# Self-attention scores and values in 64x64 tiles, with more filler products and image products in two column groups

### What is the reference?

```python
x = x + cross_attention(layernorm(x), ctx)   # 16 heads of 64; 252 context rows and 4 image rows,
                                             # low-rank additions to Wq, Wk, Wv, Wo
# image rows: ipa_k = ipa_ctx @ Wk_ipa; ipa_v = ipa_ctx @ Wv_ipa; a softmax of their own
# self-attention over 64 rows, 16 heads of 64:
X = layernorm(x)
Q, K, V = X @ Wq + bq, X @ Wk, X @ Wv
R = X @ Wr + br                              # 10 coefficients per head
extra = einsum("bhtn,ntp->bhtp", R, D_ntT)   # relative positions
A = softmax(Q K^T / 8 + causal mask + extra) @ V
x = x + A @ Wproj + bproj
x = x + ffn(layernorm(x))                    # 256 -> 1024 -> 256, block-quantised to 3 bits, exact gelu
```

### What does the change do?

Queries, keys, scores and values of self-attention are computed per head and per sequence. `by_head` puts the two sequences in the two 64-row halves of the output (two column groups of TensorE), 64 columns each. Scores and values then use 64 rows and 64 columns of the array each, four such tiles next to each other, with no zeros in their operands, so the two memsets on GpSimd go. `bqT` is written in one VectorE operation per half instead of four, `bpT` in one ScalarE operation instead of two. The scores of both halves of the heads are one block, and so are the values of the first tile. The sum of scores and relative terms becomes two operations, one for each sequence. The image products of keys and values run next to each other in two column groups with 512 columns, and the keys are then transposed. The filler block before `keys(0)` grows from 8 to 16 products, and a new block of 5 stands in step 2.

```diff
-        b_bq = sb("b_bq", [P, PAIRS])
+        b_bq = sb("b_bq", [P, H])
...
-        bqbd = sb("bqbd", [P, PAIRS, TB, 2, T])
-        bkT = sb("bkT", [P, PAIRS, P])
+        bqT = sb("bqT", [P, H, T])
+        sb("b_space", [P, H * T])
+        bkT = sb("bkT", [P, H, T])
...
-        b_s_bank, b_pt_bank, b_pv_bank = [[t7, t6], bank[2:4]], [[t7, t7], bank[0:2]], [[t6, t6], bank[4:6]]
+        b_s_bank, b_pt_bank, b_pv_bank = [turn, bank[2:4]], [[t7, t6], bank[0:2]], [[turn, turn], [bank[4:6], bank[2:4]]]
...
-                pool.memset(bqbd[:], 0.0).then_inc(S["bqbd_zero"], 1)
-                pool.memset(bpT[:], 0.0).then_inc(S["bpT_zero"], 1)
...
             def bpt_copy(t, h):
 
                 act.wait_ge(S["bpt_full"], 2 * t + h + 1)
-                if t == 0 and h == 0:
-                    act.wait_ge(S["bpT_zero"], 1)
-
-                wait(act, S["bpv_full"], 2 * t + h)
+
+                wait(act, S["bpv_full"], t)
+                act.activation(bpT[h][:], b_pt_bank[t][h][:].rearrange("p (h n) -> p h n", h=G), ACT.Copy).then_inc(S["bpt_done"], 1)
+
+            def b_first_output():
+                act.wait_ge(S["bpv_full"], 1)
                 for b in range(TB):
-                    src = b_pt_bank[t][h][b * T:(b + 1) * T].rearrange("p (h n) -> p h n", h=G)
-                    act.activation(bpT[b * T:(b + 1) * T, :, b, :], src, ACT.Copy).then_inc(S["bpt_done"], 1)
-
-            def b_output(t, h):
-                act.wait_ge(S["bpv_full"], 2 * t + h + 1)
-
-                wait(act, S["wp_full"], t)
-                act.activation(b_oT[:, G * h:G * h + G], b_pv_bank[t][h][:].rearrange("p (h b n) -> p h b n", h=G, b=TB),
-                               ACT.Copy).then_inc(S["bo_done"], 1)
+                    act.activation(b_oT[:, :, b, :], b_pv_bank[0][0][b][:].rearrange("p (h n) -> p h n", n=T), ACT.Copy).then_inc(S["bo_done"], 1)
+
+            def b_second_output(h):
+                act.wait_ge(S["bpv_full"], 2 + h)
+                act.wait_ge(S["wp_full"], 1)
+                for b in range(TB):
+                    m = act.activation(b_oT[:, G * h:G * h + G, b, :], b_pv_bank[1][h][b][:, 0:G * T].rearrange("p (h n) -> p h n", n=T), ACT.Copy)
+                m.then_inc(S["bo_done"], 1)
...
-                wait(dve, S["bs_full"], 2 * t)
-                for hh in range(2):
-                    part = slice(hh * T, (hh + 1) * T)
-                    bias = b_bq[part, G * h:G * h + G].unsqueeze(2).to_broadcast([T, G, TB * T])
-                    for b in range(TB):
-                        src = b_q_bank[t][h][part, :].rearrange("p (h b n) -> p h b n", h=G, b=TB)[:, :, b, :]
-                        dve.tensor_tensor(bqbd[part, G * h:G * h + G, b, hh, :], src, bias[:, :, 0:T], ALU.add).then_inc(S["bq_done"], 1)
+
+                wait(dve, S["bs_full"], t)
+                heads = slice(2 * G * h, 2 * G * h + 2 * G)
+                dve.tensor_tensor(bqT[:, heads, :], b_q_bank[t][h][:].rearrange("p (h n) -> p h n", n=T),
+                                  b_bq[:, heads].unsqueeze(2).to_broadcast([P, 2 * G, T]), ALU.add).then_inc(S["bq_done"], 1)
 
             def logits(t, h):
 
                 q = 2 * t + h
-                dve.wait_ge(S["bs_full"], q + 1)
+                dve.wait_ge(S["bs_full"], t + 1)
                 if h == 0:
                     dve.wait_ge(S["ex_ready"], 2 * t + 2)
 
                 wait(dve, S["bpt_full"], 2 * t + h - 1)
-                dve.tensor_tensor(lg[h][:], b_s_bank[t][h][:].rearrange("p (n j) -> p n j", j=T),
-                                  ex[:, G * h:G * h + G].rearrange("p h b j -> p (h b) j"), ALU.add).then_inc(S["added"], 1)
+                for b in range(TB):
+                    m = dve.tensor_tensor(lg[h][:].rearrange("p (h b) j -> p h b j", b=TB)[:, :, b, :],
+                                          b_s_bank[t][b][:, G * T * h:G * T * (h + 1)].rearrange("p (h j) -> p h j", j=T),
+                                          ex[:, G * h:G * h + G, b, :], ALU.add)
+                m.then_inc(S["added"], 1)
...
-            def image_keys(h):
+            def image_products(h):
+
                 pe.wait_ge(S[f"ld_ipa{h}"], 32 + 16 * (h == 0))
                 if h == 1:
 
                     pe.wait_ge(S["lora_merged"], nth("q", 3))
+                for k in range(CK):
+                    for a in range(2):
+                        m = pe.matmul(ipa_bank[a * IMAGE:(a + 1) * IMAGE], ipaT[:, k, :], w_ipa[h][:, a, k, :], start=(k == 0), stop=(k == CK - 1))
+                m.then_inc(S["ipa_full"], 1)
+
+            def image_keys(h):
+
+                pe.wait_ge(S["ipa_done"], 2 * h + 1)
                 for p in range(G):
-                    for k in range(CK):
-                        m = pe.matmul(kipa_bank[:, p * B * IPA:(p + 1) * B * IPA], w_ipa[h][:, 0, k, p * P:(p + 1) * P], ipaT[:, k, :],
-                                      start=(k == 0), stop=(k == CK - 1))
-                m.then_inc(S["ipa_full"], 1)
-
-            def image_values(h):
-                pe.wait_ge(S["ipa_done"], 2 * h + 1)
-                for k in range(CK):
-                    m = pe.matmul(vipa_bank[:B * IPA], ipaT[:, k, :], w_ipa[h][:, 1, k, :], start=(k == 0), stop=(k == CK - 1))
+                    m = pe.transpose(ipa_bank[:, p * B * IPA:(p + 1) * B * IPA], image[0:B * IPA, h * HALF + p * P:h * HALF + (p + 1) * P],
+                                     ident[0:B * IPA, 0:B * IPA])
                 m.then_inc(S["ipa_full"], 1)
...
+            def by_head(dst, w, h):
+
+                for n in range(2 * G):
+                    col = (2 * G * h + n) * DH
+                    for k in range(DK):
+                        for b in range(TB):
+                            m = pe.matmul(dst[b * T:(b + 1) * T, n * T:(n + 1) * T], w[:, k, col:col + DH], bxnT[:, k, b * T:(b + 1) * T],
+                                          start=(k == 0), stop=(k == DK - 1))
+                return m
+
             def b_queries(t, h):
                 b_weights(t)
                 if t == 0 and h == 1:
 
-                    pe.wait_ge(S["bq_done"], 4)
-                for p in range(G):
-                    col = (G * h + p) * P
-                    for k in range(DK):
-                        m = pe.matmul(b_q_bank[t][h][:, p * P:(p + 1) * P], b_wq[:, k, col:col + P], bxnT[:, k, :], start=(k == 0), stop=(k == DK - 1))
-                m.then_inc(S["bq_full"], 1)
+                    pe.wait_ge(S["bq_done"], 1)
+                by_head(b_q_bank[t][h], b_wq, h).then_inc(S["bq_full"], 1)
 
             def b_keys(t, h):
                 b_weights(t)
 
                 pe.wait_ge(S["r_sum"], t + 1)
                 if t == 0 and h == 0:
-                    pe.wait_ge(S["bq_done"], 8)
+                    pe.wait_ge(S["bq_done"], 2)
                 elif t == 0:
                     pe.wait_ge(S["z_done"], 2)
-                for p in range(G):
-                    col = (G * h + p) * P
-                    for k in range(DK):
-                        m = pe.matmul(b_k_bank[t][h][:, p * P:(p + 1) * P], b_wk[:, k, col:col + P], bxnT[:, k, :], start=(k == 0), stop=(k == DK - 1))
-                m.then_inc(S["bk_full"], 1)
+                by_head(b_k_bank[t][h], b_wk, h).then_inc(S["bk_full"], 1)
...
-            def b_scores(t, h):
-                pe.wait_ge(S["bq_done"], 8 * t + 4 * h + 4)
-                pe.wait_ge(S["bk_done"], 2 * t + h + 1)
+            def b_scores(t):
+                pe.wait_ge(S["bq_done"], 2 * t + 2)
+                pe.wait_ge(S["bk_done"], 2 * t + 2)
                 if t == 0:
 
-                    pe.wait_ge(S["bv_done"], h + 1)
-                for p in range(G):
-                    for b in range(TB):
-                        n = TB * p + b
-                        for hh in range(2):
-                            m = pe.matmul(b_s_bank[t][h][hh * T:(hh + 1) * T, n * T:(n + 1) * T], bqbd[:, G * h + p, b, hh, :],
-                                          bkT[:, G * h + p, b * T:(b + 1) * T], start=True, stop=True)
+                    pe.wait_ge(S["bv_done"], 2)
+                for p in range(PAIRS):
+                    for hh in range(2):
+                        for b in range(TB):
+                            rows = slice(b * T, (b + 1) * T)
+                            m = pe.matmul(b_s_bank[t][b][hh * T:(hh + 1) * T, p * T:(p + 1) * T], bqT[rows, 2 * p + hh, :], bkT[rows, 2 * p + hh, :],
+                                          start=True, stop=True)
                 m.then_inc(S["bs_full"], 1)
...
-            def b_pvs(t, h):
-                pe.wait_ge(S["bpt_done"], 4 * t + 2 * h + 2)
+            def b_pvs(t, halves):
+                pe.wait_ge(S["bpt_done"], 2 * t + halves[-1] + 1)
                 pe.wait_ge(S["bv_done"], 2 * t + 2)
-                if t == 0 and h == 1:
-
-                    pe.wait_ge(S["bo_done"], 1)
-                for p in range(G):
-                    for hh in range(2):
```

(95 more changed lines are left out.)

6 lines of the change are left out of this document (2 added, 4 removed).

### Where does the old version spend its time?

The page is one execution under the profiler, slowest core; times in us unless marked ns, Lnnn a source line. Parts: engine busy times, 40 slices in busy tenths (PEclk is TensorE's granted clock), DMA queues, the critical chain, the costliest instruction groups (busy, mean ns, idle before and its releaser), DMA issues.

```text
span 201.2 us, 3586 instructions; the slowest of 8 cores (191.1 to 201.2 us)
## 1 busy us (share of the span) xinstructions
PE 179.8 (89%) x1351; PEld 126.5 (63%) x1351; DVE 126.4 (63%) x347; ACT 82.5 (41%) x188; POOL 37.6 (19%) x42
## 2 busy tenths in 40 slices
PE   5997699988999599978999999899989999989663
PEld 2443383846785376855768867688748997664222
DVE  0756924156699856997262745564437959586993
ACT  2044030364555446625663456152233441645322
POOL 2024414070069200070015000000040040000220
PEclk9999955799999889997999999999999999999999
DMA  5899989944900000000097005102500510000001
GB/s 123 230 247 213 213 223 271 206 119 130 343 6 5 0 0 4 2 0 3 22 373 295 1 3 168 41 3 104 105 3 40 139 35 3 2 0 0 3 0 54
DMA packets 14423, 18.77 MB, mean 93 GB/s; under 512 B 5531, under 2 KB 9891, under 8 KB 14406
## 3 DMA queue, kind: packets, MB, share of 16 engines
q1 hardware_dynamic: 14406, 18.54, 33.5%
HBM read 17.16 MB, written 1.32 MB: 92 GB/s over the span
## 4 chain that ended last, share of the span: by engine, by line
PE 54%; DVE 22%; DMA 10%; ACT 8%; issue 3%; SPq 2%; DVEq 0%
PE bank L1114 7%; PE bank L1185 7%; DMA lora_raw_q<-in_lora 7%; PE bank L1131 5%; PE bank L1147 5%; DVE pr L786 4%; PE bank L1277 4%; PE bank L1288 3%; DMA w_raw<-in_w_fc 3%; PE bank L1263 3%; PE bank L1098 3%; ACT pr L512 3%; PE bank L1178 2%; DVE w_amax L812 2%; PE bank L1301 2%
## 5 line engine op out<-in xcount | busy, mean ns | idle before, releaser
L1338 PE MATMUL bank<-fcrow,ones 128*128 128x512 bf16 x83 | 21.5, 417 | 2.0 <-POOL fcrow L441 2.0
L489 ACT ACTIVATE kT<-bank 128x504 f32<-128x504 f32 x16 | 9.4, 589 | 19.6 <-PE bank L1114 19.6
L1338 PEld LDWEIGHTS bank<-fcrow,ones 128*128 128x128 bf16 x83 | 8.5, 106 | 13.1 <-issue 4.0
L786 DVE TENSOR_SCALAR pr<-pr,rinv 128x252 f32<-128x252 f32 x32 | 15.8, 537 | 0.6
L512 ACT ACTIVATE pr<-bank,negmax 128x252 f32<-128x252 f32 x32 | 14.6, 464 | 0.0
L429 POOL TENSOR_SCALAR_AFFINE_SELECT ex<-ex 64x1024 f32<-64x1024 f32 x4 | 4.7, 1164 | 52.2 <-DMA ex<-z_scratch 52.1
L496 ACT ACTIVATE v<-bank 128x512 f32<-128x512 f32 (+1 forms) x16 | 9.6, 598 | 9.2 <-PE bank L1131 9.2
L416 POOL COPY kT<-kipa 128x8 f32<-128x8 f32 x16 | 5.7, 377 | 40.7 <-PE bank L1147 27.7
L792 DVE COPY oT<-bank 128x128 f32<-128x128 f32 x16 | 4.6, 286 | 13.5 <-PE bank L1178 13.5
L1147 PE MATMUL bank<-kT,qT 64*64 64x256 f32 x128 | 10.4, 446 | 2.7 <-ACT pr L512 2.2
L1178 PEld LDWEIGHTS bank<-pT,v 128*64 128x64 f32 x256 | 8.8, 137 | 5.3 <-issue 3.2
(11 more groups left out here) (166 smaller groups left out, 408.4 us busy)
## 6 DMA issues: line engine op xcount, KB each, us to landing
w_ipa<-in_W_ipa SPq DMA_DIRECT2D x4, 384.0 KB, 13.3
ctx_raw<-in_ctxT SPq DMA_DIRECT2D x2, 512.0 KB, 14.3
a_wk<-in_Wk SPq DMA_DIRECT2D x2, 512.0 KB, 14.6
a_wv<-in_Wv SPq DMA_DIRECT2D x2, 512.0 KB, 15.3
a_wq<-in_Wq SPq DMA_DIRECT2D x2, 512.0 KB, 15.4
a_wo<-in_Wo SPq DMA_DIRECT2D x1, 1024.0 KB, 15.4
w_raw<-in_w_fc SPq DMA_DIRECT2D x1, 1024.0 KB, 6.8
w_raw<-in_w_proj SPq DMA_DIRECT2D x1, 1024.0 KB, 8.9
```

The source lines that it names most:

```text
L786: dve.tensor_scalar(pr[q][:, b, 0:ORG], pr[q][:, b, 0:ORG], rinv[q][:, 0, b:b + 1], None, ALU.mult)
L1338: pe.matmul(spare[:], ones[:], fcrow[:, 0:512], start=True, stop=True)
```

### What were the times without the change?

| what | value |
|---|---|
| median of 3 runs (range) | 201.47 us (199.58 to 202.22) |
| profiled execution: its own time; span of its slowest core (core 4) | 203.1 us; 201.2 us |
| spans of the eight cores | 191.1 to 201.2 us |
| busy on core 4: TensorE products, weight loads, VectorE, ScalarE, GpSimd | 89%, 63%, 63%, 41%, 19% of the span |
| core 4, chain that ended last | TensorE 54%, VectorE 22%, DMA 10%, ScalarE 8% |
| VectorE writes of `bqbd`: 16 of 64x256 | 6.1 us, 417 ns each |
| ScalarE writes of `bpT`: 64x512 each | 585 ns each |
| cross-attention scores in 64x64 tiles, on the chain: 16 instructions of 256 columns | 1.09 us |
| granted clock of core 4 at 25 to 35, 35 to 40, 65 to 70, 70 to 75, 90 to 95 us | 0.50, 0.69, 0.88, 0.77, 0.77 |
| granted clock of core 1, and of core 5, at 30 to 35 and 35 to 40 us | 0.85 and 0.81; 0.83 and 0.83 |

### Faster or slower?

Change in run time: -3.2%.

The changed kernel takes 194.58 us (median of 4 runs, 193.92 to 195.07), against 201.82 us (199.58 to 202.22) before: the ratio, estimated from the single runs, is 0.9675, with a 95% interval of 0.9588 to 0.9763. The profiled execution took 194.6 us; its slowest core spans 192.7 us, the quickest 187.0.

A forecast was written before the change was run, and what follows sets the result against it. The prediction took the slowest core, set apart by TensorE's clock, as the bound: 201.5 - 4 (fillers and image products) + 0.5 (fillers without a wait) - 1.5 (self-attention) = 196.5 us, 8 times in 10 between 192.5 and 201.

The forecast's parts named there:

- the clock of the slow core sets the time: Whole kernel: the slowest core bounds it, 201.2 us at mean granted clock 0.949, against 191.5 us at full clock.
- eight more fillers hold the clock: Before the first keys: fillers fill TensorE's 1.80 us wait; if the clock holds, about half of 12 us comes back.
- Half a microsecond for fillers where there was no wait: At the start: fillers add 0.5 us to the forecast where TensorE had no wait.
- the image products of one half of the heads fall from 3.6 to 2.1 us: Early image block, full clock: 512-column products in two column groups plus four transposes shorten it from about 3.6 us.
- cores 1 and 5 hold the time at 196 to 198 us: They lose clock only after 30 us, beyond the fillers' reach, so the new slowest core stands there before the rest.
- the term for image products and fillers together, 4 us less 0.5: Early stretch, slowest core: both save 4 us, less 0.5 us for fillers where TensorE had no wait.
- 1.5 to 2 us: Self-attention as a whole: net saving of this size, entered in the sum as 1.5 us.
- 3 us for scores and values: Self-attention: at 20 ns an instruction in four tiles, scores and values together take this much less.
- 1.5 and 0.5 for the writes: Self-attention: fewer VectorE query-operand writes save perhaps 1.5 us on the path, the shorter probabilities copy 0.5 us in the tail.
- 2.5 for queries and keys: Self-attention: each query or key block takes 2.2 us instead of 1.8 to 2.0, some 2.5 us more over eight blocks.

### Why was the prediction right, and which of its steps were not?

The prediction was 196.5 us, from 192.5 to 201, and faster by over 2%; measured were 194.58 us, 3.6% less than 201.82. Its whole was right; how it split the gain was not.

**The main cause is the new image products.** With the old ones alone put back, the kernel takes 199.23 us instead of 194.58: 4.7 of the 7.2 us (4.1 if the slowest run is left out). With the old self-attention alone put back it takes 195.96 us: 1.4 us. With the extra fillers alone taken out it takes 193.71 us: there they gave nothing. Alone in the kernel before, the image products give 197.5 us (on a chip where that kernel took 204.06, and 199.29 at best) and the fillers 198.26, from 202: the two cure in part the same loss, so their gains don't add up.

The profiled executions show two ways in which the image products act. At full clock the first keys to the first scores take 11.3 us with the old and 11.8 with the new products, and the second to the third scores 15.0 and 12.7: that is 1.7 us from length. Above its 11.3 us the first of these stretches lost another 3.1 us in the mean of the cores and 6.4 at most before; above its 11.8 it lost 0.8 and 1.7 after. Not all of this loss is the clock: three cores of the kernel before also waited 2.4 to 3.6 us for late value weights, one core of the kernel after 1.08 us.

**That the clock of the slow core sets the time was right.** The slowest core of before (mean clock 0.949) needed 17.7 us from its first keys to its first scores, a core at full clock 11.3. After, no core needs more than 13.5, and the slowest span fell by 8.5 us where the mean fell by 5.3. Some 3 us of the 8.5 lie elsewhere: the same core lost its clock a second time between 65 and 100 us, which the prediction didn't count. In the three profiled kernels with the old image products one or two cores lose 3 us there, in the five with the new ones none loses over 1.7; whether the products are the reason is not shown.

**That eight more fillers hold the clock was right only beside the old image products.** The prediction saw the 1.80 us wait in front of the clock's fall and took the wait for the whole cause. With the fillers alone the loss at the start is gone in all cores of the one profiled execution (11.2 to 11.8 us from the first keys to the first scores). But with the new image products and only eight fillers it does not come back: two cores waited 1.41 and 1.44 us and kept a clock of 1.00, and no core needed more than 13.5 us. What TensorE had run behind the wait in the kernel before, sixteen-column products and then 512-column products with 16 rows of output, counts as well. With the new products run twice, so that the block was as long as the old ones, a core kept the clock at 1.00 behind a wait of 1.74 us; with the new products alone in the kernel before, a core waited 2.14 us and lost the clock, but for some 3 us in all (0.95 and 0.71 in two stretches of 5 us), where the slow cores of before, behind 1.80 and 1.82 us, were without it for some 13 and 10. These are single cores of single executions: they point to the kind of product and don't settle how much each of the two weighs.

**Half a microsecond for fillers where there was no wait was too low for the start, and its effect on the kernel is open.** With 16 fillers the first keys begin 0.8 us later in the mean than in the kernel before (23.0 for 22.2 us), and 1.6 later than in the changed kernel with eight (21.4), on the early cores by more. The changed kernel was 0.9 us slower with them than without. But with the old self-attention and the new image products the kernel with 16 fillers took 195.96 us and the one with eight, on another chip, 197.5.

**That the image products of one half of the heads fall from 3.6 to 2.1 us was right as a length and wrong as a path.** The prediction counted the first of the two image blocks, at the start, and had no term for the second. The lengths came out at 1.84 and 0.35 us. In the first block they buy nothing at full clock: first keys to first queries took 5.98 us before and 6.03 after (core 0 of each). The old value products (1.8 us) had run while VectorE merged the query weights; now TensorE waits 1.20 us for those weights instead, and the image keys, ready later, keep the first scores back by another 0.5 us. On three of the eight cores the clock then falls behind that new wait, for another 1.6 us. In the second block, where nothing hid them, the whole time comes back and more. The second and the third scores on core 3, before and after, from the timelines:

```profile
52.53 1.09 PE L1147 MATMUL bank<-kT,qT 64*64 64x256 f32 x16
...
67.49 1.09 PE L1147 MATMUL bank<-kT,qT 64*64 64x256 f32 x16 [0.84 <-ACT pr L512]
```

```profile
46.70 1.09 PE L1148 MATMUL bank<-kT,qT 64*64 64x256 f32 x16
...
59.44 1.09 PE L1148 MATMUL bank<-kT,qT 64*64 64x256 f32 x16 [0.35 <-ACT pr L513]
```

That is 15.0 us before and 12.7 after. 1.4 of the 2.2 us is the shorter image work. The rest are waits for the softmax, that before stood in front of the transposes (1.19 us) and the scores (0.84 us) and after only in front of the scores (0.35 us); the new block of five fillers (some 1.1 us) lies in that gap and costs nothing: without it the shortest of these stretches is 12.8 us. Running the new products twice shows the same from the other side: this stretch grows by exactly their 1.8 us, and the kernel by 2.6 to 3.0 us.

**That cores 1 and 5 hold the time at 196 to 198 us failed.** It treated the loss of those two cores, a wait for late weights and a lower clock behind it, as untouched. The shorter second block counts in every core, also in these. The late weights still occur: with the old image products put back two cores waited for them, with the new ones run twice two cores, with the new ones once in one kernel of four a single core. In the kernel with the doubled products the clock was 1.00 behind a wait of 3.22 us, where before it had been 0.81 behind 3.62 us. How often the weights come late may be chance, as each kernel was profiled once. So the term for image products and fillers together, 4 us less 0.5, was mis-sized: the kernel with these two and the old self-attention took 195.96 us, 6.1 under 202.04.

**Self-attention came out as its total, not as its terms.** Predicted were 1.5 to 2 us, measured 1.4 by the kernel with the old one put back, and 1.5 us in the stretch itself (55.5 to 54.0). But the terms named for it, 3 us for scores and values, 1.5 and 0.5 for the writes, less 2.5 for queries and keys, add up to 2.5 us and not to the 1.5 that went into the sum. Queries and keys cost less than the 2.5 us that were added: 2.02 us for a block alone and 3.88 for two in a row, against 2.00 and 3.77 before, or 1.79 where one stood alone behind other work; some 1 us over eight. Scores gained more: 17 ns an instruction and not 20, so 1.09 us for 2.16. The values came out as predicted (0.67 us for 1.02), and so did the write of the query operand (one of 0.68 us for four of 0.42). Against that, a new wait appeared in the tail, 0.69 us for the normalised probabilities of the second tile, in front of transposes that had followed without idle time before: TensorE has become quicker than the softmax on VectorE there. That a total of 1.5 met the measured 1.4 is therefore partly luck. The Trainium skill, TensorEngine Tiling (Array Packing), Key Properties, has tiles at different places of the array run in parallel; the trace agrees, with 64-column instructions at 34 ns in two tiles and 17 ns in four.

### What carries over to other kernels?

A shorter block is worth its length only where no other engine's work ran under it: of two equal image blocks one gave 2.2 us and the other, at full clock, nothing, and the timeline before shows which (what waits behind the block, and for whom). Fillers and better products can cure the same loss of clock, so measure each alone and each taken out; fillers that saved 3.8 us in the old kernel saved nothing in the changed one, which took 193.71 us without them and 194.58 with them. When eight cores differ by 10 us, cut their spans at common points and compare the spread of each stretch: the slowest core's worst stretch is the target.

### What did the runs show of the hardware?

In four 64x64 tiles, f32 instructions of 64 columns took 17 ns each on average (64 in 1.09 us), half of the 34 ns in two 128x64 tiles; the start times in the trace lie 6 to 7 ns apart within a group of four, and the next group follows after 38 to 39 ns. That is below the least distance of about 25 ns between matmuls, however few the columns, that the Trainium skill has in TensorE: Matmul & The Clock Gate, "Wait — 56ns, not 53.3ns?"; the measurement decides here. The image products of keys and values, 512 columns in two column groups (96x512, eight instructions), took 1.84 us together, the time of four such instructions in one group (1.82 us before).

The granted clock fell, and stayed down, while TensorE had work without a gap: on core 3 of the kernel before it was 0.57 and then 0.50 in stretches in which the engine was busy for all of their 5 us, behind a wait of 1.82 us and with sixteen-column products among the work. With 512-column products in their place, on other cores, the clock was 1.00 behind waits of 1.41 and 1.74 us; behind one of 2.14 us it was 0.71 in the next 5 us and 1.00 in the 5 us after that.
